# A recommendation tower on one core: interact of every tile in high and low parts, two results moved, the last merge in two pieces

**Trace summary.** How to read it: one execution, slowest core, us unless ns; L and a number is a source line. 1 busy time by engine, 2 the same in 40 slices (tenths; PEclk the granted TensorE clock), 3 DMA queues, 4 the chain that set the end, 5 groups by cost and what they waited for, 6 DMA issues and landing times.

```text
span 171.0 us, 4766 instructions
## 1 busy us (share of the span) xinstructions
PE 140.1 (82%) x1882; PEld 100.3 (59%) x1882; DVE 108.5 (63%) x418; ACT 80.3 (47%) x192; POOL 103.5 (61%) x114
## 2 busy tenths in 40 slices
PE   1494889498928398996999799699796999968895
PEld 1371446365425396564979474587775565567783
DVE  3898252876734857786768765857667758973400
ACT  3004265553486637245564634374537544732233
POOL 5787777777777777777777777777777700000000
PEclk9999699999999879999999999999999999999999
DMA  5601651281111111111111111111111100000000
GB/s 177 243 12 30 154 225 30 46 309 35 30 30 23 34 24 30 29 27 30 27 24 31 27 34 24 29 33 23 34 27 24 31 12 0 4 4 0 0 6 0
DMA packets 4952, 8.15 MB, mean 48 GB/s; under 512 B 2105, under 2 KB 2617, under 8 KB 4802
## 3 DMA queue, kind: packets, MB, share of 16 engines
q0 software_dynamic: 3328, 3.41, 10.4%
q1 hardware_dynamic: 1298, 3.99, 6.5%
q10 hardware_dynamic: 304, 0.45, 1.0%
HBM read 7.84 MB, written 0.00 MB: 46 GB/s over the span
## 4 chain that ended last, share of the span: by engine, by line
POOL 55%; PE 20%; issue 18%; DMA 3%; DVE 2%; ACT 1%; POOLq 1%; DVEq 0%
POOL e L283 55%; PE p_o L400 3%; PE p_u L350 2%; PE p_gr L386 2%; PE p_y L438 2%; PE p_o L449 2%; DMA rows_in<-in_rows_in 2%; DMA e<-in_table,index 1%; PE p_tr L414 1%; PE p_u L477 1%; PE p_y L372 1%; POOLq L66 1%; PE p_eg L335 1%; PE p_tr L418 1%; PE p_u L325 1%
## 5 line engine op out<-in xcount | busy, mean ns | idle before, releaser
L283 POOL DMA_INDIRECT e<-in_table,index x104 | 101.3, 974 | 32.7 <-issue 31.4
L755 DVE TENSOR_REDUCE ss<-sq 128x16 f32<-128x512 f32 x32 | 21.5, 680 | 13.5 <-ACT sq L910 12.7
L737 DVE SCALAR_TENSOR_TENSOR prod<-e,p_eg 128x64 f32<-128x64 f32 x104 | 16.0, 217 | 18.6 <-PE p_eg L335 18.4
L299 PE MATMUL p_tr<-setup,e 128*128 128x128 f32 x52 | 9.5, 300 | 17.3 <-DMA e<-in_table,index 17.2
L350 PE MATMUL p_u<-wt,e 128*128 128x192 f32 (+4 forms) x128 | 21.8, 316 | 0.0
L350 PEld LDWEIGHTS p_u<-wt,e 128*128 128x128 f32 x128 | 20.4, 202 | 1.6 <-DVE e L749 1.1
L299 PEld LDWEIGHTS p_tr<-setup,e 128*128 128x128 f32 x52 | 6.0, 147 | 24.4 <-DMA e<-in_table,index 19.2
L765 DVE TENSOR_TENSOR items<-p_y,rs 128x512 f32<-128x512 f32 x30 | 19.3, 686 | 1.3
L910 ACT ACTIVATE sq<-p_y 128x512 f32<-128x512 f32 x30 | 16.1, 589 | 3.8 <-PE p_y L372 3.8
L386 PEld LDWEIGHTS p_gr<-items 128*32 128x32 f32 x1024 | 11.3, 109 | 9.2 <-issue 7.8
L372 PE MATMUL p_y<-u,wgt 64*128 64x512 f32 x60 | 15.3, 589 | 0.0
(11 more groups left out here) (164 smaller groups left out, 210.9 us busy)
## 6 DMA issues: line engine op xcount, KB each, us to landing
e<-in_table,index POOLq DMA_INDIRECT x104, 2.4
wl<-in_wl SPq DMA_DIRECT2D x1, 1280.0 KB, 5.9
w<-in_w SPq DMA_DIRECT2D x1, 768.0 KB
dense_wd<-in_dense_wd SPq DMA_DIRECT2D x1, 641.0 KB, 6.2
w_w<-in_w_w SPq DMA_DIRECT2D x1, 513.0 KB
w_dense<-in_w_dense SPq DMA_DIRECT2D x1, 512.0 KB, 6.5
wsi_touch<-in_wsi_touch ACTq DMA_DIRECT2D x1, 247.0 KB, 4.5
setup<-in_setup ACTq DMA_DIRECT2D x1, 160.5 KB, 2.7
```

The source lines that it names most:

```text
L283: pool.indirect_dma_start(e[:, t, :], None, a["table"], bass.IndirectOffsetOnAxis(ap=index[:, t:t + 1], axis=0),).then_inc(first_rows if t ...
L299: last = pe.transpose(p_tr[:, i * P:(i + 1) * P], e[:, lo + 2 * i:lo + 2 * i + 2, :].rearrange("p h d -> p (h d)"), ident[:, :])
L737: last = dve.scalar_tensor_tensor(prod[:, t * DIM:(t + 1) * DIM], e[:, at + t, :], 1.0 / EMB, p_eg[:, t * DIM:(t + 1) * DIM], ALU.mult, AL ...
L755: dve.tensor_reduce(ss2[:, h, :], sq[:, h, :].rearrange("p (b j) -> p b j", j=PROJ), AX_X, ALU.add).then_inc(ss2_done, 1)
```

**Timings so far.**

| what | before |
|---|---|
| median of 3 runs | 173.83 us (171.91 to 174.12) |
| profiled execution: its own time, and its span | 172.9 us, 171.0 us |
| PE busy, share of the span | 140.1 us, 82% |
| DVE busy | 108.5 us, 63% |
| ACT busy | 80.3 us, 47% |
| POOL busy | 103.5 us, 61% |
| chain that ended last, by engine | POOL 55%, PE 20%, issue 18%, DMA 3%, DVE 2%, ACT 1% |

**Reference program.**

```python
# 512 samples; e: 26 embedding rows of 64 numbers per sample, gathered from 26 tables by ids
x = layer_norm(dense @ Wd.T, gd, bd)                       # 512 x 128
y = layer_norm(einsum('bnd,ed->bne', e, Ws), gs, bs)       # 26 rows of 128 per sample
y = layer_norm(einsum('bne,pn->bep', y, Wsi), gsi, bsi)    # 32 mixed rows per sample
T = concatenate([x[:, None, :], swapaxes(y, 1, 2)], axis=1)
Z = einsum('bnd,bmd->bnm', T, T)                           # 33 x 33 products per sample
z = layer_norm(Z[:, TRIL_I, TRIL_J] @ Wl.T, gl, bl)        # the first 384 columns are kept
h = concatenate([z, 0 for the masked columns, dense], axis=1)
h = maximum(h @ W_top1 + b_top1, 0.0)
h = maximum(h @ W_top2 + b_top2, 0.0)
out = h @ W_top3                                           # 512 x 1
```

**Change tried.** Every tile's interact now works on split operands, as the last tile's did: `interact` multiplies the high part of the products by both parts of the weights (ten products) and `interact_low` the low part by the high weights (five). ScalarE makes the high part (`high_main`), VectorE the rest (`high_x`, `split_z`). Behind the loop the orders of the three engines change; `result` of tiles 0 and 1 and its copy are the first instructions there and use another bank; `turn_z` of tile 2 stands between the last `fields` and the last `project`; its `gain_z_by_parts` is in two calls; the last merge is two calls, of the first twelve and the last four columns of each half.

```diff
+EARLY, LATE = (0, GROUPS // 2 - CG), (GROUPS // 2 - CG, GROUPS // 2)
...
-        first_y, middle_y, last_y = p_u[0], p_o, p_tr
+        first_y, middle_y, last_y = p_eg, p_o, p_tr
...
             def move_x(k, bank, at, span):
-                pe.wait_ge(merged, k + 1)
+                pe.wait_ge(merged, k + (2 if k == LAST else 1))
...
             def interact(k, js, bank=p_o):
                 if js[0] == 0:
-                    pe.wait_ge(we_ready, KX)
-                    wait(pe, h2_ready, k)
-                    pe.wait_ge(z_moved, k + 1)
-                    pe.wait_ge(sum_placed, k + 1)
+                    if k < LAST:
+                        wait(pe, h2_ready, k)
+                    else:
+                        pe.wait_ge(y_normed, 2 * ROUNDS)
+                    pe.wait_ge(we_split, KX)
+                    pe.wait_ge(z_early, k + 1)
                 for j in js:
                     if j == JX:
-                        pe.wait_ge(x_moved, k + 1)
-                    last = pe.matmul(bank[:, :], z_q[:, k % 2, j, :, :].rearrange("p b g -> p (b g)"), we[:, j, :], start=(j == 0),
-                                     stop=(j == KX - 1))
-                if js[-1] == KX - 1:
-                    last.then_inc(fin_done, 1)
-            def last_interact(k):
...
+                        pe.wait_ge(z_high, k + 1)
+                    for weight in (we_h, we_l):
+                        pe.matmul(bank[:, :], z_h[:, j, :, :].rearrange("p b g -> p (b g)"), weight[:, j, :],
+                                  start=(j == 0 and weight is we_h), stop=False, skip_group_check=True)
+
+            def interact_low(k, bank=p_o):
+                pe.wait_ge(z_split, 2 * k + 2)
                 for j in range(KX):
+                    last = pe.matmul(bank[:, :], z_l[:, j, :, :].rearrange("p b g -> p (b g)"), we_h[:, j, :],
+                                     start=False, stop=(j == KX - 1), skip_group_check=True)
                 last.then_inc(fin_done, 1)
...
                     if c == 1:
                         interact(k - 1, range(2, KX))
+                        interact_low(k - 1)
...
             q, k = ROUNDS - 1, LAST          # TensorE behind the loop
+            pe.wait_ge(h2_ready, k - 1)
+            pe.wait_ge(prod_done, q - 1)
+            result(first_y, slice(0, (k - 1) * P))
             transposes(q - 1)
             fields(q - 2)
+            pe.wait_ge(y_ready, 1)
             e_gram(q - 1)
-            interact(k - 1, range(0, 1))
+            interact(k - 1, range(0, 2))
             project(q - 2)
             sample_gram(q - 3)
-            interact(k - 1, range(1, 2))
+            interact(k - 1, range(2, 4))
             fields(q - 1)
-            interact(k - 1, range(2, 3))
+            interact(k - 1, range(4, KX))
             transposes(q)
-            interact(k - 1, range(3, 4))
+            interact_low(k - 1)
             e_gram(q)
             project(q - 1)
-            interact(k - 1, range(4, KX))
+            sample_gram(q - 2)
             fields(q)
-            sample_gram(q - 2)
+            pe.wait_ge(u_copied, q)
+            turn_z(k - 1, (p_u[0],) * (KEPT // P))
             project(q)
-            turn_z(k - 1, (p_u[1],) * (KEPT // P))
-            pe.wait_ge(h2_ready, k - 1)
-            pe.wait_ge(u_copied, ROUNDS - 1)
-            result(first_y, slice(0, (k - 1) * P))
             sample_gram(q - 1)
             hidden1_by_parts(k - 1)
             sample_gram(q)
...
-            last_interact(k)
+            interact(k, range(KX), last_o)
+            interact_low(k, last_o)
...
             def merge(k, span=ALL_GROUPS):
-                dve.wait_ge(gr_copied, CHUNKS * k + CHUNKS)
+                dve.wait_ge(gr_copied, CHUNKS * k + CHUNKS - (0 if span[1] == ALL_GROUPS[1] else 1))
...
+            def high_x(k):
+                if k < LAST:
+                    dve.wait_ge(x_moved, k + 1)
+                dve.wait_ge(sum_placed, k + 1)
+                dve.wait_ge(zx_clear, 1)
+                wait(dve, fin_done, k)
+                dve.tensor_copy(z_h[:, JX, :, :], z_q[:, k % 2, JX, :, :]).then_inc(z_high, 1)
+
+            def split_z(k, main):
+                dve.wait_ge(z_early, k + 1)
+                dve.tensor_tensor(z_l[:, 0:JX, :, :], main, z_h[:, 0:JX, :, :].bitcast(F32),
+                                  ALU.subtract).then_inc(z_split, 1)
+                dve.wait_ge(z_high, k + 1)
+                dve.tensor_tensor(z_l[:, JX, :, :], z_q[:, k % 2, JX, :, :], z_h[:, JX, :, :].bitcast(F32),
+                                  ALU.subtract).then_inc(z_split, 1)
...
                 norm_scale(q)                # VectorE in the loop
+                if k >= 1 and c == 0:
+                    high_x(k - 1)
...
                 if k >= 1 and c == 1:
+                    split_z(k - 1, z_q[:, (k - 1) % 2, 0:JX, :, :])
                     out_stats(k - 1)
                     out_scale(k - 1)
...
             rows_sum(q - 1)                  # VectorE behind the loop
             rows_scale(q - 1)
+            split_z(k - 1, z_q[:, (k - 1) % 2, 0:JX, :, :])
             norm_sum(q - 2, 0)
             norm_sum(q - 2, 1)
             norm_scale(q - 2)
+            out_stats(k - 1)
             rows_sum(q)
             rows_scale(q)
-            out_stats(k - 1)
+            out_scale(k - 1)
             norm_sum(q - 1, 0)
             norm_sum(q - 1, 1)
-            out_scale(k - 1)
             norm_scale(q - 1)
             norm_sum(q, 0)
             norm_sum(q, 1)
             norm_scale(q)
+            merge(k, EARLY)
             add_dense(k - 1)
-            merge(k)
+            merge(k, LATE)
             place_late(k)
...
+            def high_main(k):                # ScalarE
+                act.wait_ge(z_moved, k + 1)
+                act.activation(z_h[:, 0:JX, :, :], z_q[:, k % 2, 0:JX, :, :], ACT.Copy).then_inc(z_early, 1)
...
                     place_main(k - 1, p_o, ALL_GROUPS)
+                    high_main(k - 1)
                     place_x_rows(k - 1, p_gr, MOVE_X, ALL_GROUPS, 1)
...
             q, k = ROUNDS - 1, LAST          # ScalarE behind the loop
+            copy_y(first_y, 0, k - 1, 1)
             copy_et(q - 1)
...
             copy_et(q)
+            out_root(k - 1)
             row_root(q)
             squares(q - 1, 0)
             squares(q - 1, 1)
             place_x(q - 1)
+            copy_gram(q - 2)
             copy_u(q)
-            out_root(k - 1)
+            gain_z_by_parts(k - 1, p_u[0], range(0, 1))
             norm_roots(q - 1)
-            copy_gram(q - 2)
+            gain_z_by_parts(k - 1, p_u[0], range(1, KEPT // P))
             place_x(q)
             squares(q, 0)
             squares(q, 1)
-            gain_z_by_parts(k - 1, p_u[1])
             norm_roots(q)
             copy_gram(q - 1)
-            copy_y(first_y, 0, k - 1, 1)
             copy_gram(q)
             place_high()
```

More of the change, by code:

```diff
@@ L392, in interact @@
                 if js[0] == 0:
-                    pe.wait_ge(we_ready, KX)
-                    wait(pe, h2_ready, k)
-                    pe.wait_ge(z_moved, k + 1)
-                    pe.wait_ge(sum_placed, k + 1)
+                    if k < LAST:
[4 more added lines that the diff above has]
+                    pe.wait_ge(z_early, k + 1)
                 for j in js:
                     if j == JX:
-                        pe.wait_ge(x_moved, k + 1)
-                    last = pe.matmul(bank[:, :], z_q[:, k % 2, j, :, :].rearrange("p b g -> p (b g)"), we[:, j, :], start=(j == 0),
-                                     stop=(j == KX - 1))
-                if js[-1] == KX - 1:
-                    last.then_inc(fin_done, 1)
-            def last_interact(k):
-                pe.wait_ge(y_normed, 2 * ROUNDS)
-                pe.wait_ge(we_split, KX)
-                pe.wait_ge(z_early, 1)
-                for j in range(KX):
[L411 to L419, removed]
+                        pe.wait_ge(z_high, k + 1)
[4 more added lines that the diff above has]
+                pe.wait_ge(z_split, 2 * k + 2)
+                for j in range(KX):
+                    last = pe.matmul(bank[:, :], z_l[:, j, :, :].rearrange("p b g -> p (b g)"), we_h[:, j, :],
+                                     start=False, stop=(j == KX - 1), skip_group_check=True)
                 last.then_inc(fin_done, 1)
@@ L790, in place_late @@
                 link(last)
[L791 to L799, removed]
+                high_x(k)
+                split_z(k, p_u[0][:, :].rearrange("p (j b g) -> p j b g", j=JX, b=4))
             def out_stats(k, bank=p_o):
@@ L958, in place_high @@
                 act.wait_ge(mv_done, LAST + 1)
+                act.wait_ge(fin_done, LAST)
                 act.activation(z_h[:, 0:JX, :, :], p_u[0][:, :].rearrange("p (j b g) -> p j b g", j=JX, b=4),
@@ L987, in gain_z, with gain_z_by_parts @@
                 last.then_inc(h0_ready, 1)
-            def gain_z_by_parts(k, bank=p_o):
```

(3 more changed lines are left out.)

**Effect.** Slower: a run takes 4.1% more time than it did.

The changed kernel took 181.87 us (median of 6 runs, 179.11 to 184.01) against 173.72 us before (171.91 to 174.25). It is slower: ratio 1.041, 95% interval 1.033 to 1.048. That ratio, like those of the experiments, is taken without the runs that lie more than 1.5% above the fastest of their kernel (three of these six), so the loss is some 7 us by it and 8.15 us by the medians. The profiled execution took 180.17 us, with a span of 178.4 us.

What follows compares the result with a forecast made beforehand. The prediction took the gathers to set the start and VectorE's order most of what follows. Its terms, +0.3 - 0.5 = -0.2 us, less than the earlier runs' spread, went with a forecast of 173.4 us, between 171.4 and 174.9 us.

Steps and rivals of the forecast that it cites:

- The gathers wait for nothing that the change touches: In the loop: the gathers, which set the start where the change acts, depend on nothing changed; no size given.
- tile 2's extra copies and splits in the loop cost nothing: In the loop: the added work costs no time if the engines catch up before the last gathered rows land.
- +0.3 us from the statistics ahead of the last row sums: Behind the loop: tile 2's statistics, now before the last rows_sum, make the last sample_gram about 0.3 us later.
- -0.5 us from the merge in two pieces: At the end: three quarters of the merge's columns move ahead of the last copy, taking off about 0.5 us.
- forecast 0.6: Behind the loop: statistics hold VectorE until about 141.9 us, so the last fields come 0.6 us later.
- The way in which it ends slower: Behind the loop: statistics' wait delays the last row sums by 1.2 us or more, none won back; about 174.9 us.

**Why the prediction was wrong.**

The forecast was no change, 173.4 us; the kernel became slower, to 181.87 us. The main cause, shown by runs: in the loop, in tiles 0 and 1, TensorE stops for two splits that VectorE makes too late in its fixed order, the low part of a tile's products (`z_l`, made by `split_z`) and the low part of the weights (`we_l`, which the kernel before made at the same place, but needed only for the last tile). With both made earlier, and no work taken away, the kernel took 172.35 us against 172.88 before (ratio 1.001, interval 0.997 to 1.006). With only `split_z` moved, from behind the second norm of its round to ahead of that round's first sum, the ratio fell from 1.041 (1.033 to 1.048) to 1.013 (1.003 to 1.023). With only the weights' splits moved, all into round 3, it was 1.036 (1.027 to 1.046): by the times their own share is not clear.

Point by point:

- *The gathers wait for nothing that the change touches.* Right: their last issue was over at 136.90 us against 136.86.
- *So tile 2's extra copies and splits in the loop cost nothing as long as the engines catch up before the last rows land.* This is the step that failed. Tiles 0 and 1 got the same copies and splits and stood at nothing without a reason, and the condition was never looked at. TensorE had not caught up: the last transposes, at 139.22 us before, started at 146.94. The copies and splits were weighed as work, which the kernel can take, as the 172.35 us show, and not by their place in the order. `interact_low` follows `interact` at once in TensorE's order, while `split_z` stands in VectorE's order behind a norm that begins only when TensorE has finished `project` of the same round. In tile 1 that is a chain through ScalarE and VectorE of 5.5 us (109.12 to 114.64); TensorE works through the first part of it and stops for 3.1 us, with the transposes of the next rounds behind it, whose rows were there. The Trainium skill (Perfetto Trace Analysis, Sequencer Loop) describes that an instruction goes into its engine's queue and waits there for its semaphores; the trace agrees so far as the transposes of round 11, with no wait for rows of their own, started at 116.99 us, behind the low products that had waited until 114.69.
- The sum of that, by the starts of the transposes: from round 6 to round 7, with tile 0's interact between, 17.46 us instead of 9.34, and from round 10 to round 11, with tile 1's, 13.84 instead of 8.65, 13.3 us lost in all. From round 7 to 10 and from 11 to 15 TensorE won back 4.8 us net, as its waits there for gathered rows (3.4 us before) and for the scaled `z` of tiles 0 and 1 (2.7 us before) were gone. Round 6 had begun 0.8 us earlier, so the last transposes were 7.7 us late.
- Such a wait is not dear by itself. With nothing but a wait for the same round's norm put into the kernel before, at the same place, it took 173.17 us (ratio 1.003): the float32 products there, 2.84 us, covered most of the norm. The change brought the wait and at once shortened the work that would have covered it, to 1.66 us.
- Behind the stops the granted clock fell to 0.50. With the two waits for `z_l` filled by products that nobody reads, the low products of tile 1 ran in 1.43 us instead of 2.50, and that stretch was 1.0 us shorter: there most of the loss is the waiting. In tile 0's stretch the clock counts for more. With the weights' splits made in round 3 it kept the full clock and was 4.66 us shorter, of which the waits explain 1.0 us; the other 3.7 us, an estimate by difference, go with the clock.
- *Behind the last transposes: +0.3 us from the statistics ahead of the last row sums, -0.5 us from the merge in two pieces.* About right. The last `fields` came 4.88 us after the last transposes instead of 4.46 (+0.4; forecast 0.6), the last `sample_gram` at 12.7 us in both (forecast +0.3), and the merge on the path fell from 0.73 to 0.30 us (-0.4). This part of the span was 31.5 us against 31.8; with tiles 0 and 1 put back as they were and this part kept, it was 31.8 us, so the gain is not shown.
- *The way in which it ends slower: the statistics' wait, 174.9 us.* Not the way it went; that delay was 0.4 us. The figure does not follow from its terms either: 1.2 us in place of the 0.3 us in the forecast of 173.4 us gives 174.3 us.

What stays open: how much of the wider spread of the changed kernel (179.11 to 184.01 us) comes from where the low clock falls. The mean granted clock of its six runs lies between 0.925 and 0.952, lowest in the two longest, but the clock was not tried by itself.

**What to carry to other kernels.**

When a change puts a product on one engine that needs a small result of another, look up in both orders what stands ahead of each in the same round, for every round and not only the last: work that is ready early but written late holds up the waiting engine until the chain ahead of it is through. A kernel bound by its gathers forgives lateness only up to the slack that its engines have: here 4.8 of 13.3 us were won back. And a faster product can uncover a latency that the slower one hid, so count what work is left between the signal and the wait.

**What was not expected of the hardware.**

The same stop did not always cost the clock. With only the weights' splits made earlier, TensorE waited for `z_l` twice, 3.35 and 3.31 us. Behind the first wait it kept the full clock, and the five low products took 1.43 us; behind the second they took 2.50 us, and the granted clock was 0.57 from 110 to 114 us. Against the run with `split_z` moved as well, the stretch with the first stop was 3.6 us longer, without the clock's fall, and the one with the second 4.5 us, with it.

Three float32r products for one float32 product were still less time: the fifteen of the last tile took 3.66 us in the kernel before, where float32 needed 1.88 us for two blocks and 2.84 us for three, 4.7 us in all.
